# An attention and expert kernel: expert blocks of 128 slots, three to a window, in place of one block of 512

## What was changed

Blocks become 128 slots: 71 are needed at most, 72 are run, three in each of the windows 6 to 29. Window 5 has one step with the first block's transpose. In a window the parts alternate, the first layer's four products of a block in one bank (steps 0, 2 and 5), then the second layer's result together with the transpose of the next block (steps 1, 4 and 6); the steps 3 and 7 have no expert part. Each block has a weight gather, a scatter and a sum with its bias on POOL, and the weights of three blocks and the rows of four windows have places. SP copies all weights before it loads the first window's maxima, and its later transfers are issued in another order. The divisors, statistics and projection of a batch move to other steps, and the inverse square root of the first three batches is made on POOL by iteration, in place of a root on ScalarE and reciprocals on VectorE.

```diff
-BLOCK = 512
-SLOT_BLOCKS = 2 * B * S // BLOCK + E - 1
+BLOCK = P
+IN_WINDOW = 3
+FFN_WINDOWS = -(-(2 * B * S // BLOCK + E - 1) // IN_WINDOW)
+SLOT_BLOCKS = FFN_WINDOWS * IN_WINDOW
...
-        FFN_FIRST = 5
-        FFN_LAST = FFN_FIRST + SLOT_BLOCKS - 1
-        FFN_STEPS = tuple(range(7))
+        FFN_FIRST = 6
+        FFN_LAST = FFN_FIRST + FFN_WINDOWS - 1
+        FFN_STEPS, TURN_STEPS = (0, 1, 2, 4, 5, 6), (7,)
...
+        def banks_back(steps):
+            return len(NARROW) if (STEPS * U + len(steps)) % len(NARROW) == 0 else 2
...
                     store_parts(1)
+                    sp.wait_ge(late_in, 3 * 16)
+                    sp.dma_start(per_expert[:, :, 0:F], w1).then_inc(experts_in, 16)
+                    for t in range(FT):
+                        sp.dma_start(per_expert[:, :, F + t * D:F + (t + 1) * D],
+                                     w2[:, t * P:(t + 1) * P, :]).then_inc(experts_in, 16)
+                    sp.dma_start(per_expert[:, :, B1_AT:B2_AT].rearrange("e p c -> p e c"), b1_in[:]).then_inc(experts_in, 16)
+                    sp.wait_ge(b2_ready, 1)
+                    sp.dma_start(per_expert[:, :, B2_AT:WC], b2_rows[:].unsqueeze(1).to_broadcast([E, P, D])).then_inc(experts_in, 16)
                     load_max(0)
                     store_parts(2)
-                    sp.wait_ge(late_in, 3 * 16)
-                    sp.dma_start(per_expert[:, :, 0:F], w1).then_inc(experts_in, 16)
-                    copy_weights(0, 1)
                     load_max(1)
                     store_parts(3)
                     load_unit(2)
...
+                    for w in range(1, NW - 1):
+                        store_sums(w - 1)
+                        load_blocks(w + 2 - FFN_FIRST)
+                        load_max(w + 1)
...
+                    def hidden(w, k, i):
+                        n = ffn_tile(2 * k, FFN_STEPS)
+                        pe.wait_ge(tile_out, first_tile(w) + (n + 1 - len(NARROW) + CREDIT_EXP))
+                        if k:
+                            pe.wait_ge(tile_out, first_tile(w) + (ffn_tile(2 * k - 1, FFN_STEPS) + 1 + CREDIT_EXP))
+                        pe.wait_ge(block_weights_in, block_of(w, k) * 16 + 16)
+                        for m in range(FT):
+                            last = mm(tile_bank(n)[:, m * BLOCK:(m + 1) * BLOCK], WB[:, k, m * P:(m + 1) * P],
+                                      YX[:, place(i, k, 1), BLOCK:2 * BLOCK], start=True, stop=True)
+                        last.then_inc(tile_ready, 1)
+
+                    def results(w, k, i, ahead):
+                        n = ffn_tile(2 * k + 1, FFN_STEPS)
+                        pe.wait_ge(tile_out, first_tile(w) + (n + 1 - len(NARROW) + CREDIT_EXP))
+                        pe.wait_ge(tile_out, first_tile(w) + (ffn_tile(2 * k, FFN_STEPS) + 1 + CREDIT_EXP))
                         to = tile_bank(n)
...
+                        for m in range(FT):
+                            last = mm(to[:, 0:D], HID[:, m, :], WB[:, k, F + m * D:F + (m + 1) * D], start=m == 0, stop=m == FT - 1)
+                        if ahead:
+                            if k == IN_WINDOW - 1:
+                                pe.wait_ge(block_rows_in, (w - FFN_FIRST) * 16 + 32)
+                                last = turn_slots(to, i + 1, 0)
+                            else:
+                                last = turn_slots(to, i, k + 1)
                         last.then_inc(tile_ready, 1)
...
+                    def take_hidden(w, k):
+                        n = ffn_tile(2 * k, FFN_STEPS)
+                        act.wait_ge(tile_ready, first_tile(w) + (n + 1))
+                        for m in range(FT):
+                            last = nc.scalar.activation(HID[:, m, :], tile_bank(n)[:, m * BLOCK:(m + 1) * BLOCK], ACT.Relu,
+                                                        bias=WB[:, k, B1_AT + m:B1_AT + m + 1])
+                        last.then_inc(tile_out, 1)
+
+                    def take_results(w, k, i, ahead):
+                        n = ffn_tile(2 * k + 1, FFN_STEPS)
+                        act.wait_ge(tile_ready, first_tile(w) + (n + 1))
+                        if not isinstance(w, int) or w >= FFN_FIRST + 2:
+                            act.wait_ge(y_placed, block_of(w - 2, k) * 16 + 16)
+                        cols = slice(0, 2 * BLOCK if ahead else BLOCK)
+                        nc.scalar.copy(YX[:, place(i, k), cols], tile_bank(n)[:, cols]).then_inc(tile_out, 1)
...
+                    def place_results(w, k):
+                        i, j = w - FFN_FIRST, block_of(w, k)
+                        pool.wait_ge(tile_out, first_tile(w) + ffn_tile(2 * k + 1, FFN_STEPS) + 1 + CREDIT_EXP)
+                        rows = YX[:, place(i, k), 0:D]
+                        ch.link(tt(rows, rows, WB[:, k, B2_AT:B2_AT + D], ALU.add))
+                        if j:
+                            pool.wait_ge(y_placed, j * 16)
+                        pool.indirect_dma_start(
+                            out=y_rows, out_offset=bass.IndirectOffsetOnAxis(ap=XR[:, i % 4, k, D:D + 1].bitcast(U32), axis=0),
+                            in_=rows, in_offset=None).then_inc(y_placed, 16)
...
+                    def ffn(w, k):
+                        if w == FFN_FIRST - 1:
+                            load_weights(k)
+                        if is_ffn(w):
+                            place_results(w, k)
+                            load_weights(block_of(w + 1, k))
...
+                    def inverse_roots(b):
+                        pool.wait_ge(row_var, b + 1)
+                        ts, half = nc.gpsimd.tensor_scalar, s8[:]
+                        ch.link(ts(r8[:].bitcast(I32), v8[:].bitcast(I32), -0.5, ROOT_GUESS, ALU.mult, ALU.add))
+                        for _ in range(3):
+                            ch.link(tt(half, r8[:], r8[:], ALU.mult))
+                            ch.link(tt(half, half, v8[:], ALU.mult))
+                            ch.link(ts(half, half, -0.5, 1.5, ALU.mult, ALU.add))
+                            ch.link(tt(r8[:], r8[:], half, ALU.mult))
...
                         split_max(2 * u + 1)
                         first_rows(2 * u)
-                        ffn(2 * u)
+                        ffn(2 * u, 0)
+                        ffn(2 * u, 1)
+                        if start_of is not None:
+                            divide(start_of)
+                        ffn(2 * u, 2)
+                        if start_of is not None:
+                            residual(start_of)
                         stage_v(u + 1, 0)
                         stage_v(u + 1, 1)
                         split_max(2 * u + 2)
                         first_rows(2 * u + 1)
-                        ffn(2 * u + 1)
...
+                        ffn(2 * u + 1, 0)
...
                         for t in range(2, STEPS):
                             stage_v(u + 1, t)
...
+                            if t == 4:
+                                ffn(2 * u + 1, 1)
+                        ffn(2 * u + 1, 2)
```

More of the change, by code:

```diff
@@ L267, in item_at, with steps_of, logits_tile, ffn_tile @@
             return (i % 2) * (ITEMS // 2) + i // 2
-        FFN_FIRST = 5
-        FFN_LAST = FFN_FIRST + SLOT_BLOCKS - 1
-        FFN_STEPS = tuple(range(7))
+        FFN_FIRST = 6
+        FFN_LAST = FFN_FIRST + FFN_WINDOWS - 1
+        FFN_STEPS, TURN_STEPS = (0, 1, 2, 4, 5, 6), (7,)
         FFN_TILES = len(FFN_STEPS)
-        TURN_IN, HIDDEN, RESULT = 0, 1, 1 + FT
-        RT = BT // 2
-        assert RESULT + 2 == FFN_TILES
+        assert FFN_TILES == 2 * IN_WINDOW
         def is_ffn(w):
             return FFN_FIRST <= w <= FFN_LAST
+        def steps_of(w):
+            return FFN_STEPS if is_ffn(w) else TURN_STEPS if w == FFN_FIRST - 1 else ()
         def first_tile(w):
             if isinstance(w, int):
[L285 to L294, removed]
+                return (w * (STEPS * U) + len(TURN_STEPS) * (w >= FFN_FIRST)
+                        + FFN_TILES * min(max(w - FFN_FIRST, 0), FFN_WINDOWS))
+            return w * (STEPS * U + FFN_TILES) - (FFN_FIRST * FFN_TILES - len(TURN_STEPS))
+        def logits_tile(t, u, steps):
+            return t * U + u + sum(step < t or step == t and u >= NC for step in steps)
+        def ffn_tile(k, steps):
+            return steps[k] * U + NC + k
+        def banks_back(steps):
+            return len(NARROW) if (STEPS * U + len(steps)) % len(NARROW) == 0 else 2
         def tile_bank(n):
             return bank[:, NARROW[n % len(NARROW)], :]
-        def logits_bank(t, u, wide, ffn):
-            return bank[:, WIDE[u], :] if wide else tile_bank(logits_tile(t, u, ffn))
+        def logits_bank(t, u, wide, steps):
+            return bank[:, WIDE[u], :] if wide else tile_bank(logits_tile(t, u, steps))
         UC = UH * S
@@ L357, in build @@
             one_row = sb(two, "one_row", [PARTS, S], BF16)
[L361 to L364, removed]
```

(100 more changed lines are left out.)

148 lines of the change are left out of this document (47 added, 101 removed).

## The computation

```python
xn = _layernorm(x)
# attention, on xn plus a position encoding
logits = jnp.einsum('bhqd,bhkd->bhqk', Q, K) / scale * scale_matrix
attn = jax.nn.softmax(logits, axis=-1)
out = jnp.einsum('bhqk,bhkd->bhqd', attn, V)
out = out.transpose(0, 2, 1, 3).reshape(B, S, d) @ Wo.T + bo
a = xa + out                                  # xa: xn with positions
attn_out = (a - mean(a)) / jnp.sqrt(var(a) + eps_rby) * gamma_rby + ln_beta
# experts
probs = jax.nn.softmax(xn @ gate_w + gate_b); _, idx = jax.lax.top_k(probs, 2)
h1 = jax.nn.relu(jnp.einsum('th,ehf->etf', xn, w1) + b1[:, None, :])
out_e = jnp.einsum('etf,efh->eth', h1, w2) + b2[:, None, :]
ffn_out = jnp.einsum('eth,te->th', out_e, mask)
return x + attn_out + ffn_out
```

## The kernel as it stood

| what | value |
|---|---|
| median of 3 runs | 1013.05 us (1012.48 to 1015.51) |
| profiled execution, its time | 1012.79 us |
| its span | 1010.5 us |
| busy: TensorE, VectorE, ScalarE, POOL | 873.0, 746.3, 688.8, 403.2 us |
| granted TensorE clock, mean | 0.926 of full speed |
| weight gathers on POOL (L1516), 23 | 979 ns each to issue; 28.8 us idle before them, 22.3 of it until a transfer into weight_rows had ended |
| result scatters on POOL (L1526), 92 | 981 ns each |
| moved by DMA | 78.70 MB, mean 78 GB/s |

### Profiler output for the unedited kernel

The page is one execution under the profiler, slowest core; times in us unless marked ns, Lnnn a source line. Parts: engine busy times, 40 slices in busy tenths (PEclk is TensorE's granted clock), DMA queues, the critical chain, the costliest instruction groups (busy, mean ns, idle before and its releaser), DMA issues.

```text
span 1010.5 us, 17412 instructions
## 1 busy us (share of the span) xinstructions
PE 873.0 (86%) x5409; PEld 291.3 (29%) x5409; DVE 746.3 (74%) x864; ACT 688.8 (68%) x1300; POOL 403.2 (40%) x517
## 2 busy tenths in 40 slices
PE   1775879997799999999999989899999999899871
PEld 1551211111233333333333323333333333231111
DVE  7978889997377787777777787777777697789016
ACT  2231258886488877777787867878778777878770
POOL 4444665761242515163333425182333444271210
PEclk9865879999799999999999989999999999999885
DMA  8223064333212231212121311212121311000673
GB/s 300 86 69 98 24 181 136 98 102 61 82 32 65 66 109 51 83 52 82 52 77 57 98 35 51 77 51 83 51 83 52 118 57 52 4 29 8 85 119 104
DMA packets 65876, 78.70 MB, mean 78 GB/s; under 512 B 12174, under 2 KB 49678, under 8 KB 65662
## 3 DMA queue, kind: packets, MB, share of 16 engines
q1 hardware_dynamic: 46458, 47.67, 16.1%
q0 software_dynamic: 16528, 28.08, 10.9%
q10 hardware_dynamic: 2804, 1.85, 0.7%
HBM read 47.61 MB, written 33.65 MB: 80 GB/s over the span
## 4 chain that ended last, share of the span: by engine, by line
PE 44%; issue 18%; POOL 13%; DVE 11%; DMA 5%; SPq 4%; ACT 3%; ACTq 0%; POOLq 0%; DVEq 0%
PE bank L676 13%; PE bank L722 13%; PE bank L747 7%; PE bank L742 6%; POOL slot_rows L1503 5%; DVE row_max L1296 3%; SPq L482 2%; POOL y_rows L1526 2%; ACT shared L1041 2%; DMA attn_sums<-sums 1%; DMA work<-attn_sums 1%; PE bank L711 1%; PE bank L737 1%; PE bank L614 1%; DVE shared L1263 1%
## 5 line engine op out<-in xcount | busy, mean ns | idle before, releaser
L1296 DVE TENSOR_REDUCE row_max<-bank 128x1 f32<-128x1024 f32 x512 | 615.1, 1220 | 190.1 <-PE bank L676 183.1
L1041 ACT ACTIVATE shared<-bank 128x512 f32<-128x512 f32 x1024 | 545.9, 600 | 96.1 <-PE bank L711 90.1
L711 PE MATMUL bank<-QS,KS 51*128 51x512 bf16 x1024 | 323.1, 393 | 17.6 <-ACT shared L1041 9.8
L676 PE MATMUL bank<-KS,QS 48*128 48x512 bf16 x1024 | 310.7, 394 | 29.5 <-DVE row_max L1296 16.7
L722 PE MATMUL bank<-shared,VS 128*32 128x512 f32 x2048 | 280.2, 620 | 0.7 <-ACT shared L1041 0.7
L1486 POOL COPY VS<-V 128x32 f32<-128x32 f32 x128 | 24.5, 210 | 387.8 <-PE bank L722 387.8
L676 PEld LDWEIGHTS bank<-KS,QS 48*128 48x128 bf16 x1024 | 60.1, 95 | 363.9 <-issue 204.9
L742 PE MATMUL bank<-shared 128*128 128x512 f32 x184 | 103.2, 643 | 13.8 <-DMA shared<-weight_rows,weight_row 13.8
L1526 POOL DMA_INDIRECT y_rows<-shared x92 | 90.2, 981 | 27.4 <-issue 21.0
L747 PE MATMUL bank<-shared 128*128 128x128 f32 x736 | 94.4, 282 | 0.0
L747 PEld LDWEIGHTS bank<-shared 128*128 128x128 f32 x736 | 85.6, 192 | 19.5 <-ACT shared L1041 10.6
(11 more groups left out here) (209 smaller groups left out, 536.1 us busy)
## 6 DMA issues: line engine op xcount, KB each, us to landing
slot_rows<-shared SPq DMA_DIRECT2D x1, 5934.0 KB, 17.3
shared<-slot_rows SPq DMA_DIRECT2D x23, 258.0 KB, 5.0
attn_sums<-sums SPq DMA_DIRECT2D x128, 32.0 KB
X<-y_rows POOLq DMA_DIRECT2D x2, 2048.0 KB, 19.5
q_parts_rows<-parts SPq DMA_DIRECT2D x24, 128.0 KB
QS<-max_parts SPq DMA_DIRECT2D x192, 2.0 KB
work<-attn_sums SPq DMA_DIRECT2D x6, 512.0 KB, 6.4
KS<-k_parts_rows SPq DMA_DIRECT2D x31, 96.0 KB
```

What stands on the lines that cost most here:

```text
L676: last = mm(bank[:, 2 * (i % 2) + c, :], QS[rows, q:q + P], KS[rows, k:k + CH], start=True, stop=True)
L711: mm(logits_bank(t, u, wide, ffn), KS[rows, k:k + P], QS[rows, q:q + CH], start=True, stop=True).then_inc(tile_ready, 1)
L1041: nc.scalar.activation(probs[:, t % 2, u, :], logits_bank(t, u, wide, has_ffn), ACT.Exp).then_inc(tile_out, 1)
L1296: v_.tensor_reduce(row_max[:, half, n:n + 1], two_banks(2 * (i % 2)), AX_X, ALU.max).then_inc(item_read, 1)
```

## On the chip

New time over old: 0.971, so faster.

The changed kernel takes 984.7 us (980.9 to 987.0, four runs) against 1013.2 us: ratio 0.971 (95% interval 0.968 to 0.974), 28.5 us less. The time lies inside the stated range, but the gain is little more than half of the 51 us that were forecast.

The account below looks back on a forecast made before the run. Windows with an expert block were taken as bound by TensorE, plain ones by VectorE. Windows 40 us less, hole about 11 less, front and end 4 back: -47, about 965; batch boundaries a little, so 962 us, range 938 to 990.

Parts of the forecast that it names:

- cheaper windows with blocks: Windows with an expert block: 24 at 24.4 us replace 23 at 26.33 and one plain at 20.5, 40 us less.
- a hole before the first block: Before the first expert block TensorE worked only 9.9 of 20 us; copying weights early should remove this, about 11 us.
- the front and the end together: Weight copies ahead of the first maxima's load, and the last block delaying the last window's maxima: 4 us lost for both.
- "a little" (3): At the batch boundaries a little may be gained too, taking the forecast from about 965 to 962 us.
- a window should lose 2.4 us and stand near 24.0: In block windows TensorE's expert products fall from 8.5 to 6.2 us; 24.4 us was said, as ScalarE comes near its limit.
- Plain windows run against VectorE: In windows without an expert block VectorE, busy 18.55 of 20 us, was named the limit; one takes about 20.5 us.
- The way to be slower: Three serial weight gathers per window grow from 5.8 to over 9 us each: windows 28 us, kernel about 1045; slower chance 0.06.
- count for little: Roots and divisors lie beside the maxima and were given no size in the sum.

## Looking back

### Why the forecast held its direction and range, and where its size was off

The forecast was 962 us, 51 less: 40 us from cheaper windows with blocks, 11 from a hole before the first block, 4 back for the front and the end together, and "a little" (3) gained at the batch boundaries. The kernel gained 28.5 us, from 1013.2 to 984.7.

**Main cause.** Two gains, and a loss that was not in the sum. The copies of the weights, issued before the first window, close a hole of 16.6 us in which the first expert block had waited for them. The smaller blocks pad less, so TensorE has about 2 us of float32 products less in each window, of which 1.2 us reach the window: 24 windows of 25.1 us replace 23 of 26.33 and a plain one of 20.6, 23.8 us less. Against them the windows around the tails of batches became 9 us dearer in sum: two in which weights come late by 11 us and one in which VectorE stands still at a loop's jump by 5, while the others gave 7 back. The rest, 3 us, is mostly the front and the end.

**The hole: right, and larger than said.** With the early copies alone the kernel before took 1000.3 us, and the window of the first block 26.3 us in place of 42.9: 16.6 us against the 11 forecast, which were read from a 20 us stretch that held only a part of the hole (9.9 of its 20 us were busy, so the row itself gives 10). Early copies cost the front 3.6 us alone and 1.5 in the changed kernel.

**The windows with blocks: the term that failed.** The step was "a window should lose 2.4 us and stand near 24.0", raised to 24.4; it took 25.1, and 40 us became 24. The products cost nearly what was reckoned, 0.27 us each against 0.257. But a window with TensorE busy for 97% was treated as if all of its parts were TensorE's. Its steps differ: a step with a first layer takes 3.13 us before and 3.16 after and is full; a step without an expert part takes 2.46 to 2.55, as in plain windows. The window before had one such step (2.40 us), the window after has two. With exponentials and maxima halved these two steps fell to 2.2 us, two steps with a result lost 0.8 us together, and the window came to 23.7 with TensorE busy in all of it, near the 24.0 that pure subtraction gave; halved maxima alone had left it at 25.1. So the missing microsecond is TensorE's wait for ScalarE, which frees the banks. The exponentials were not halved alone, so what of the gain would be left beside whole maxima, 1.22 us each, is not shown. With three of the first layer's four products left out, such a step fell only from 3.16 to 2.89 us, since ScalarE is next.

**"Plain windows run against VectorE": wrong.** VectorE is busy for 92% of them, and with its maxima halved (51%) they took the same 20.6 us. They run in a round trip: logits, exponential, a bank that comes free, the last logits, products with V. The forecast used only their length, so this reading cost it nothing; a plan to relieve VectorE there would have gained nothing. The Trainium skill, Perfetto Trace Analysis, section Identifying the Most-Contended Engine, calls the engine with the highest occupancy the most contended, and busy matmul time no good measure for TensorE; by that VectorE is to be worked on first, and the measurement says otherwise here. The same page, section Optimization Strategy, says that a gap that repeats on the engine that should be full can mean too few buffers; TensorE's repeated wait of 0.60 us for a bank agrees, but a fourth bank was not tried.

**Gathers: overlooked where they count, feared where they don't.** The way to be slower was that three gathers, one behind the other, stretch every window to 28 us and the kernel to about 1045; by the forecast's own terms (24 x 28 against 626 us, 11 off, 4 back) it would be 1052. They stretched no ordinary window: with all but the first three gathers left out these stayed at 25.1 us. But that kernel took 964.0 us, 20.7 less, nearly all in five windows around the tails of batches. Two of them gave 5.4 and 5.6 us: in the window before, POOL makes roots and normalisation for 12.4 us between the first gather and the second, and TensorE then waits 2.7 and 3.0 us for weights. The forecast had roots "count for little"; 3.7 of the 12.4 us are theirs. That it is this order on POOL is read from the trace; moving it alone was not tried. In the other three windows VectorE waited 2.5 to 3.9 us for the load of a batch's sums, and TensorE for VectorE; without the gathers these waits are gone, but how the gathers hold that load up is open.

**Batch boundaries: forecast a little better, 9 us worse.** Apart from the two windows with late weights and the one in which VectorE stood still they did get better, by 7 us. They also hold the jumps back of the loops over batches. With the loops written out, the two windows in which VectorE and ScalarE had stood for 3.9 and 5.7 us came down by 5.3 and 6.9 us, and the kernel took 972.1 us. The kernel before has such loops as well: the second of these windows took 5.8 us above the ordinary there (7.5 after), and TensorE stood still in it for 2.7 us (2.4 after, no such wait with the loops written out), while the first took 0.2 above it (5.2 after). So 6.7 us of the two are new. VectorE's pause was 0.66 us before and 3.9 after, its loop's inner passes now being written out; that this made the pause longer was not tried. The front and the end, 1.5 and 3.5 us later, were sized right (4 together).

### What to carry to other kernels

Take a window apart into its steps before a saving is multiplied by the number of windows: a saving counts in the steps that the engine fills, and a step that it leaves falls only to the next limit, here a round trip through three banks. Test an engine that is 92% busy by halving its work before calling it the limit. When one gather becomes three, look for the longest piece of work in the queue that issues them, not at the average.

### What the runs showed of the hardware that was not expected

- A jump back cost microseconds in the changed kernel: VectorE resumed 3.9 us (0.66 in the kernel before) and ScalarE 5.7 us after their last instruction, and both gaps' windows shrank by 5.3 and 6.9 us in straight code. The Trainium skill, Advanced Engine Details and Errata, section Control Flow Timing, gives about 51 and 108 ns for branches; these gaps are far longer, so more than the branch is in them.
- TensorE's granted clock was 1.00 in the ordinary windows and 0.94, 0.89 and 0.84 in the windows 14, 15 and 16, in which TensorE waited for weights, for VectorE and for ScalarE: some of each stretch ran at 1.2 in place of 2.4 GHz. After the wait of 2.74 us in window 14 four products of the first layer took 1.75 us in place of 1.09, so that wait cost more than its own length.
- A gather of 128 rows, one block's weights, took 5.3 to 6.6 us to land on the chain of the kernel after, where DMA moved 146 and 150 GB/s in the windows 14 and 16, hardly longer than the first one of the kernel before (5.82).
